# Cross-attention turns: query splits at both ends of the even turns, the sums' product two score tiles later, hand-written orders for turns 1 to 3, and the value weights' splits moved ahead

### What is the reference?

```python
def xattn(x, latents, gamma_media, beta_media, gamma_lat, beta_lat, Wq, bq, Wkv, bkv, Wo, bo):
    xn = layernorm(x) * gamma_media + beta_media          # x: context, (8, 722, 512)
    ln = layernorm(latents) * gamma_lat + beta_lat        # latents: (8, 100, 512)
    q = ln @ Wq + bq                                      # 8 heads of 128
    k, v = split(concat([xn, ln], axis=1) @ Wkv + bkv)    # 822 keys
    sim = (q * 128 ** -0.5) @ k.T                         # for each head
    out = softmax(sim) @ v
    return out @ Wo + bo
```

### What does the change do?

- Queries. Before, an even turn split its sequence's second query group after its first VectorE jobs and the next sequence's first group in its middle. Now the second group is split at the turn's begin and the next first group at its end, on both engines; the loads into `qf` move accordingly in the queue's order (turn 2's and 3's have places of their own).
- `spread_sums(u - 1)` stands behind score tile 5 of turn u (the sixth) instead of tile 3. In even turns VectorE takes the inverse one job later (after half of `rows_norm`).
- Turns 1, 2 and 3 have VectorE orders written out; ScalarE's orders for them change with it. Turn 1 takes the shifts and the keys' low parts before any scaling of contexts. Means of rows are stored in another order for the first sequence.
- The value weights' `wv` and `wv_h` change places in memory, so that `Wv` is loaded some turns earlier; their high parts are made in the last turn, two of the four low parts within it, and the first quarter of the output weights is split before the tail.

```diff
+    wv = mem("wv", [P, ND, INNER])
     wv_h = mem("wv_h", [P, ND, INNER], F32R)
-    wv = mem("wv", [P, ND, INNER])
...
-    tail = [("V", 0), ("C", 0), ("U", 4), ("V", 1), ("O", 0), ("U", 5), ("V", 2), ("O", 1), ("U", 6), ("V", 3), ("O", 2),
+    tail = [("V", 0), ("C", 0), ("U", 4), ("V", 1), ("O", 1), ("U", 5), ("V", 2), ("O", 2), ("U", 6), ("V", 3),
...
                 if b + 2 < B:
                     sp.wait_ge(s_mvr, 2 * (b + 2))
                     load_rows_raw(b + 2)
-                sp.wait_ge(s_qtl, 2 * (b + 1) + 1)
-                load_queries(b + 1, 1)
+                if b == 0:
+                    sp.wait_ge(s_qtl, 3)
+                    load_queries(1, 1)
                 sp.wait_ge(s_ktl, keys_done(b + 1))
                 if b + 2 < B:
                     load_keys(b + 2)
+                    sp.wait_ge(s_qtl, 2 * (b + 1) + 2)
+                    load_queries(b + 2, 0)
+                else:
+                    sp.dma_start(wv[:], a["Wv"].rearrange("(c p) n -> p c n", p=P)).then_inc(s_wvd, 16)
                 write_z(b, 0)
                 if b + 2 < B:
-                    sp.wait_ge(s_qtl, 2 * (b + 1) + 2)
-                    load_queries(b + 2, 0)
+                    sp.wait_ge(s_qtl, 2 * (b + 2) + 1)
+                    load_queries(b + 2, 1)
                 write_z(b, 1)
...
-            sp.wait_ge(s_xnl, 3 * B)
-            sp.dma_start(wv[:], a["Wv"].rearrange("(c p) n -> p c n", p=P)).then_inc(s_wvd, 16)
...
                 spread_inverse(2 * b)
-                if b + 2 < B:
+                if 0 < b < B - 2:
                     store_mean(b + 2)
                 spread_inverse(2 * b + 1)
+                if b == 0:
+                    store_mean(2)
...
-                    elif u > 1 and c == 3:
+                    elif u > 1 and c == 5:
                         spread_sums(u - 1)
...
                     else:
                         evacuate(u, 2)
-                        queries(b, 1)
+                        if u > 2:
+                            queries(b, 1)
                         evacuate(u, 3)
+                        if u == 2:
+                            for dc in range(ND):
+                                add_shift(0, dc)
...
-                elif not g and b + 1 < B:
-                    queries(b + 1, 0)
+                elif u == 2:
+                    queries(1, 1)
+                elif u == NU - 1:
+                    for k in range(ND):
+                        values_high(k)
+                if u == 1:
+                    for part in range(NP):
+                        exponentials(1, part)
+                    continue
                 add_shift(u - 1, 0)
-                if u < NU - 1:
+                if u < 4:
+                    for part in range(NP):
+                        exponentials(u, part)
+                    add_shift(u - 1, 1)
+                    add_shift(u - 1, 2)
+                elif u < NU - 1:
                     add_shift(u - 1, 1)
                     exponentials(u, 0)
                     add_shift(u - 1, 2)
                     exponentials(u, 1)
                     exponentials(u, 2)
+                    if not g and b + 1 < B:
+                        queries(b + 1, 0)
...
-            for k in range(ND):
-                values_high(k)
             add_shift(NU - 2, 3)
             for k in range(3):
                 high_unit(k)
+            output_high(0)
...
                     for half in range(2):
                         keys_centred(1, half)
+                    shifts(1)
                     queries(1, 0)
+                    for k in range(ND):
+                        keys_transposed(1, k)
+                    for part in range(NP):
+                        shift(1, part)
+                    for dc in range(ND):
+                        weighted(0, dc)
+                    continue
+                if u == 2:
+                    weights(1)
+                    first_maximum(2)
+                    rows_stats(2, 0)
+                    inverse(1)
+                    last_maximum(2)
+                    shifts(2)
+                    rows_stats(2, 1)
+                    weighted(1, 0)
+                    for part in range(NP):
+                        shift(2, part)
+                    weighted(1, 1)
+                    queries(1, 1)
+                    weighted(1, 2)
+                    rows_norm(1, 0)
+                    rows_norm(1, 1)
+                    continue
+                if u == 3:
+                    weighted(1, 3)
+                    weights(2)
+                    for part in range(3):
+                        rows_low(1, part)
+                    first_maximum(3)
+                    inverse(2)
+                    last_maximum(3)
+                    keys_centred(2, 0)
+                    shifts(3)
+                    keys_centred(2, 1)
+                    weighted(2, 0)
+                    for part in range(NP):
+                        shift(3, part)
+                    weighted(2, 1)
+                    queries(2, 0)
+                    for k in range(ND):
+                        keys_transposed(2, k)
+                    weighted(2, 2)
+                    rows_stats(3, 0)
+                    rows_stats(3, 1)
+                    continue
+                weighted(u - 2, ND - 1)
+                weights(u - 1)
+                if g:
+                    rows_low(b, 0)
+                    first_maximum(u)
+                    inverse(u - 1)
+                    rows_low(b, 1)
+                    rows_low(b, 2)
                 else:
-                    weighted(u - 2, ND - 1)
-                    weights(u - 1)
-                    if g:
-                        rows_low(b, 0)
-                        first_maximum(u)
-                        inverse(u - 1)
-                        rows_low(b, 1)
-                        rows_low(b, 2)
-                        last_maximum(u)
-                    else:
-                        queries(b, 1)
-                        first_maximum(u)
-                        inverse(u - 1)
-                        rows_norm(b, 0)
-                        rows_norm(b, 1)
-                        last_maximum(u)
+                    queries(b, 1)
+                    first_maximum(u)
+                    rows_norm(b, 0)
+                    inverse(u - 1)
+                    rows_norm(b, 1)
+                last_maximum(u)
...
                 else:
-                    if b + 1 < B:
-                        queries(b + 1, 0)
                     shifts(u)
...
+                elif b + 1 < B:
                     keys_centred(b + 1, 0)
                     keys_centred(b + 1, 1)
+                    queries(b + 1, 0)
             u = NU - 1
             shifts(u)
+            values_low(0)
             weighted(u - 1, 0)
             for part in range(NP):
                 shift(u, part)
             weighted(u - 1, 1)
+            values_low(1)
             first_sum(u)
...
-            for k in range(ND):
+            for k in range(2, ND):
                 values_low(k)
             low_unit(0)
             low_unit(1)
+            output_low(0)
```

More of the change, by code:

```diff
@@ L186, in build @@
     base = mem.at
+    wv = mem("wv", [P, ND, INNER])
     wv_h = mem("wv_h", [P, ND, INNER], F32R)
-    wv = mem("wv", [P, ND, INNER])
     wv_l = mem.over(wv, "wv_l", [P, ND, INNER], F32R)
[L192 to L195, removed]
+    rt = mem.over(wv, "rt", [P, ND, MEDIA])
+    mrow = mem.over(wv, "mrow", [P, MEDIA], skip=ND * MEDIA)
+    raws = [raw, mem.over(wv_h, "raw1", [P, KC, D], skip=ND * INNER - KC * D)]
+    assert (ND + 1) * MEDIA <= ND * INNER
     base_b = base + 6 * ND * D * 4
@@ L1501, in values_high @@
                 act.wait_ge(s_wvd, 16)
+                act.wait_ge(s_xnl, 3 * B)
                 act.copy(wv_h[:, k, :], wv[:, k, :]).then_inc(s_wvh, 1)
             def output_high(k):
-                if k == 0:
-                    act.wait_ge(s_wod, 16)
+                act.wait_ge(s_wod, 16)
+                act.wait_ge(s_qtl, NU)
+                if k == 1:
                     act.wait_ge(s_zd[0], 16 * B)
@@ L1624, in _ @@
                     evacuate(u, 0)
-                    add_shift(u - 2, ND - 1)
+                    if u > 2:
+                        add_shift(u - 2, ND - 1)
                     weights_high(u - 1, 1)
@@ L2165, in _ @@
                 weighted(u - 1, 2)
[L2166 to L2169, removed]
+                if g:
+                    if b + 2 < B:
+                        rows_stats(b + 2, 0)
+                        rows_stats(b + 2, 1)
+                elif b + 1 < B:
                     keys_centred(b + 1, 0)
                     keys_centred(b + 1, 1)
+                    queries(b + 1, 0)
             u = NU - 1
             shifts(u)
+            values_low(0)
             weighted(u - 1, 0)
```

### What did one profiled run look like?

How to read it: one execution, slowest core, us unless ns; L and a number is a source line. 1 busy time by engine, 2 the same in 40 slices (tenths; PEclk the granted TensorE clock), 3 DMA queues, 4 the chain that set the end, 5 groups by cost and what they waited for, 6 DMA issues and landing times.

```text
span 1033.8 us, 14901 instructions
## 1 busy us (share of the span) xinstructions
PE 998.5 (97%) x5274; PEld 919.0 (89%) x5275; DVE 819.9 (79%) x1083; ACT 585.1 (57%) x766; POOL 171.1 (17%) x169
## 2 busy tenths in 40 slices
PE   7999999979999999999999999999989999999995
PEld 6979999979999999999999999988867788888884
DVE  6898456898999989899899877895768847929981
ACT  3436566544647565465654646682546837838861
POOL 3715100111021011101111000100111211221220
PEclk9999999989999999999999999999998999999998
DMA  8423979462652917347183313889349946938960
GB/s 278 126 98 112 317 240 303 122 128 75 180 111 71 206 57 191 79 129 150 56 195 75 88 40 109 303 288 311 100 139 337 343 172 230 357 127 291 353 221 8
DMA packets 107118, 183.88 MB, mean 178 GB/s; under 512 B 27937, under 2 KB 48929, under 8 KB 107059
## 3 DMA queue, kind: packets, MB, share of 16 engines
q1 hardware_dynamic: 102834, 172.64, 54.2%
q0 software_dynamic: 4224, 10.46, 4.2%
HBM read 146.94 MB, written 37.11 MB: 178 GB/s over the span
## 4 chain that ended last, share of the span: by engine, by line
PE 76%; DMA 9%; DVE 6%; issue 3%; ACT 2%; SPq 2%; POOL 0%; ACTq 0%; DVEq 0%; POOLq 0%
PE bank L585 21%; PE bank L586 21%; PE bank L587 21%; DMA qf<-scr_q 4%; DMA stage<-in_W 2%; PE bank L1337 1%; PE bank L1061 1%; PE bank L1063 1%; PE bank L1062 1%; DMA xin<-in_x 1%; PE bank L1156 1%; PE bank L1186 1%; PE bank L1187 1%; PE bank L1141 1%; PE bank L1140 1%
## 5 line engine op out<-in xcount | busy, mean ns | idle before, releaser
L1735 DVE TENSOR_TENSOR wsl<-stage,wsh 128x2048 fp32r<-128x2048 f32 x63 | 143.6, 2291 | 24.5 <-ACT wsh L1525 20.4
L585 PE MATMUL bank<-ph,xn_h 128*128 128x400 f32 x384 | 139.6, 364 | 0.0
L585 PE MATMUL bank<-qt_h,xt_h 128*128 128x400 f32 x384 | 134.4, 350 | 0.0
L586 PE MATMUL bank<-pl,xn_h 128*128 128x400 f32 x384 | 132.8, 346 | 0.0
L586 PE MATMUL bank<-qt_l,xt_h 128*128 128x400 f32 x384 | 132.5, 345 | 0.0
L587 PE MATMUL bank<-ph,xn_l 128*128 128x400 f32 x384 | 132.3, 345 | 0.0
L587 PE MATMUL bank<-qt_h,xt_l 128*128 128x400 f32 x384 | 132.3, 345 | 0.0
L1525 ACT CAST wsh<-stage 128x2048 fp32r<-128x2048 f32 x63 | 120.4, 1918 | 16.5 <-DMA stage<-in_W 9.7
L1475 ACT ACTIVATE pa<-bank,rsr 128x400 f32<-128x400 f32 x96 | 56.6, 591 | 79.0 <-PE bank L587 78.9
L1498 ACT ACTIVATE zf<-zf,gbm 128x400 f32<-128x400 f32 x64 | 39.8, 627 | 102.1 <-DVE zf L2001 102.1
L585 PEld LDWEIGHTS bank<-ph,xn_h 128*128 128x128 f32 x384 | 72.9, 190 | 2.5 <-issue 0.3
(11 more groups left out here) (278 smaller groups left out, 2372.4 us busy)
## 6 DMA issues: line engine op xcount, KB each, us to landing
stage<-in_W SPq DMA_DIRECT2D x63, 1024.0 KB, 7.0
scr_q<-st SPq DMA_DIRECT2D x16, 800.0 KB, 6.5
qf<-scr_q SPq DMA_DIRECT2D x16, 800.0 KB, 6.7
scr_z<-zf SPq DMA_DIRECT2D x16, 800.0 KB, 4.5
zr<-scr_z SPq DMA_DIRECT2D x16, 800.0 KB, 6.1
rt<-in_ctxT SPq DMA_DIRECT2D x7, 1444.0 KB, 20.0
raw<-in_ctx SPq DMA_DIRECT2D x8, 768.0 KB, 5.8
raw<-in_ctx SPq DMA_DIRECT2D x8, 512.0 KB
```

The lines of the kernel that those rows point to most:

```text
L585: pe.matmul(dest, lh, rh, start=start and k == 0, stop=False)
L586: pe.matmul(dest, lh, rl, start=False, stop=False)
L1735: return dve.tensor_tensor(dst, src, high.bitcast(F32), ALU.subtract)
```

### How long did it take before?

| what | value |
|---|---|
| time, median of 3 runs | 1032.18 us (1031.29 to 1032.27) |
| the profiled execution | 1035.53 us, span 1033.8 us |
| TensorE busy | 998.5 us, 97% of the span |
| VectorE busy | 819.9 us, 79% |
| ScalarE busy | 585.1 us, 57% |
| GpSimd busy | 171.1 us, 17% |
| mean granted TensorE clock | 0.985 |
| chain that ended last, by engine | TensorE 76%, DMA 9%, VectorE 6%, issue 3% |

### What happened to the run time?

The kernel now needs 2.4% more time.

The change made the kernel slower: 1057.08 us against 1032.22 us, each the median of 8 runs; ratio 1.0235, 95% interval 1.0212 to 1.0258. The profiled execution has a span of 1054.4 us against 1033.8.

A forecast was written before the change was run, and what follows sets the result against it. The prediction took TensorE to bound the attention, with only its waits to be gained. Its terms summed to -5.5 + 5.5 us, about nothing: 1031.8 us, range 1026 to 1036.5.

The forecast's parts named there:

- The start gains 3.5 us net: Turns 1 to 4: shifts and keys ahead of the scaling start turn 2 earlier and spare low clock; net -3.5 us.
- The step that failed first: Turn 3: VectorE's written order is longer than the turn, which gives back some 3 us around turn 4.
- An odd turn loses 0.7 us: Late sums' product idles VectorE about 2.1 us; TensorE waits about 0.7 us; turns 5 to 13 3.5 us, turn 15 about 2.
- An even turn loses nothing: No loss priced; two of three waits for maxima, 0.75 us each, follow late query loads and should go: -1.5 us.
- The end gains 0.5 us: At the kernel's end, the moves of the weights gain about 0.5 us.
- The other side: Early gains hold through turn 4, VectorE catches up and the odd waits shrink: 1026 us; chance of faster 0.40.

### Why was the prediction wrong?

The main cause of the outcome is that three pieces of the new order each bring TensorE to a stop: its waits from 150 to 700 us grew from 10.5 to 31.1 us, about what the span grew by (1033.8 to 1054.4). (A turn is one of the attention's 16 passes over the keys. The sums' product is the small TensorE job that adds up a turn's weights; their inverse goes by way of HBM to all partitions and then scales the contexts.) Taken back one after the other: 1057.1 us as changed; 1047.8 with the query load of turn 5 moved behind the latents' keys (-9.2); 1037.7 with the sums' product behind the fourth score tile again from turn 5 on (-10.2); 1032.7 with the other query loads held until the inverse sums have landed (-5.0), which is the time before. Each of these times is uncertain by 2 to 4 us, and the sizes hang on the order of taking back: with the sums' product put back in all turns and nothing else, the kernel took 1055.2 us, as TensorE then waits 8.9 us for the sums themselves in turns 2 and 4. The late product is also enough for nearly as much by itself: put alone into the kernel before, it made 1055.1 us.

Point by point:

- *The start gains 3.5 us net.* The forecast was that shifts and keys ahead of the scaling let turn 2 start earlier, spare the low clock and the wait for the first sums, and that turn 3's long VectorE order gives 3 us back. The gains came: TensorE no longer waited for turn 1's shifts (3.64 us before), the clock stayed at 1.00 from 210 to 215 us instead of 0.57, and from turn 0's sums' product, which the change leaves in its place, to turn 1's it took 28.1 us instead of 31.4, although the latter stands two tiles (about 4.4 us) later. What was given back was mis-sized: from there to turn 4's sums' product it took 17.2 us more. With all three pieces taken back the start still gained nothing: from turn 0's sums' product to turn 4's, at the same places, it took 126.7 us against 126.0 before, and TensorE waited 3.0 us for a scaling in turn 3 and 1.7 us for maxima in turn 4.
- *The step that failed first: the DMA queue was not followed in order.* The prediction costed turn 3 by VectorE's list only. The written order puts the split of the third sequence's first query group near the end of turn 3 (272.06 us). The queue waits for it with a load of queries, and the latents' keys and the raw rows of later turns stand behind that wait. TensorE stood 7.62 us for the keys and VectorE 7.77 us for the rows. A wait of 3.90 us for turn 4's maxima followed; with the load moved behind the keys 2.7 us of it stayed, so the queue explains only the smaller part of that one.
- *An odd turn loses 0.7 us.* The mechanism was half right: the late product makes VectorE wait at the inverse (1.42 us; the forecast was 2.1). But the price was taken from the wrong follower. VectorE's next jobs are the rows' low parts, which the very next context reads, one context block (about 3.7 us) ahead of the transposes of the maxima that the prediction looked at; so TensorE lost 1.44 us in every odd turn from 5 to 13, 7.2 us together, twice the forecast of 3.5. In turn 15 it waited 1.7 us where about 2 was forecast, but 1.43 of them at the context and not at the transposes: the size came by luck.
- *An even turn loses nothing.* This was not priced. The move of the query load was counted only as a gain, since it takes away two waits of 0.75 us, and those did go. But the move also changed what is under way when GpSimd's small store of the inverse sums leaves. In the kernel before, a query load of 800 KB left 1.3 us ahead of the small store, and GpSimd's next step came 5.7 to 6.6 us after that load's issue. Now a store of 800 KB leaves 0.4 us behind the load as well, and it took 8.8 to 9.6 us; GpSimd waited up to 5.4 us for the small store in even turns, 1.4 to 1.7 in odd ones, and TensorE lost up to 1.6 us. With the inverse 2 us earlier in VectorE's order the small store landed no earlier in three of the four turns that waited; with the load held back, and with it the large store behind it, it was answered in 1.4 us, and the waits vanished. The Trainium skill, in "DMA: Bandwidth & Descriptors", section "Issuing engines are not separate DMA queues", says that DMAs started by ScalarE, SyncE and GpSimd run on the same 16 engines and interleave. The traces agree: GpSimd's store paid for SyncE's transfers, 5.3 us against 1.4.
- *The end gains 0.5 us.* The moved splits of the value weights cut TensorE's wait for the last low part in the value products from 1.48 to 0.34 us. The whole stretch from turn 15's sums to the end took 369.5 us instead of 373.1, but 370.2 to 373.7 in six other kernels with the same end, so no gain of that stretch is shown.
- *The other side.* It was named as early gains that hold, to 1026 us; they did not hold. The sum priced each reorder by VectorE's list; the loss came from orders that two engines and a queue share.

### What carries over to other kernels?

When a job is moved later on one engine, list what the waiting engine has behind that wait in its program order, and price the first of these that the bottleneck reads, not the one that looks most urgent. A DMA queue is such an engine too: a load that waits on a semaphore holds everything issued behind it (here the queue issued nothing for 31 us), so when the split that frees a buffer is moved, look at what the queue would send next. And a small transfer on a round trip that the bottleneck waits for should not be issued just behind large ones; holding back a large load that had time, with the large store behind it, until the small one had landed took 5.0 us off the kernel.

### What did the runs show of the hardware?

- What a small store (100 x 4 floats, from GpSimd) cost beside large transfers from SyncE's queue. With nothing large issued in the 10 us ahead of it, GpSimd's wait for it was 1.4 to 1.7 us (odd turns 5 to 13 of the kernel after). Issued 1.3 us behind an 800 KB load, it was answered 5.7 to 6.6 us after the load's issue (even turns 2 to 12 of the kernel before). With an 800 KB store 0.4 us behind that load, it was answered 9.0 to 9.7 us after the load's issue, whether it left 1.3 or 3.3 us behind the load (turns 8, 10 and 12 of the two kernels that differ in when the inverse is taken; in turn 6 it was 8.6 and 6.3 us). So the load and the store both count, the store for about 3 us; this compares kernels that differ elsewhere too, and the store alone was not moved.
- The issue of a DMA itself can take longer: the first of the latents' keys took 3.01 us right behind a query load, a store and a small load, and 0.53 us in the kernel before, where the queue had issued nothing for 11 us. What holds the issue was not tested.
- TensorE's wait of 7.62 us cost more than itself: behind it the granted clock was 0.50 in the stretch from 280 to 285 us, that is 1.2 GHz, and TensorE's first nine products started about 0.33 us apart instead of 0.18, some 1.5 us together.
